# First experts' phase: batched marks, VectorE remainders, and logits with tokens as the moving operand

**Profile.** One profiled execution on the slowest core, in us unless ns is written; L12 is line 12 of the kernel. 1 busy time (PEld: TensorE's weight loads), 2 busy tenths in 40 slices (PEclk: granted clock), 3 DMA queues, 4 the chain that ended last, 5 costly groups with the idle time before them and its releaser, 6 DMA issues.

```text
span 3580.0 us, 51276 instructions
## 1 busy us (share of the span) xinstructions
PE 2778.1 (78%) x17846; PEld 1920.8 (54%) x17846; DVE 2414.7 (67%) x4090; ACT 1790.6 (50%) x4144; POOL 1433.4 (40%) x943
## 2 busy tenths in 40 slices
PE   4778888888888888877668944788888888738990
PEld 2344455544445555444358933566666666527980
DVE  3999899989989999998476554445455455523336
ACT  3566666656666666665325452244453444423435
POOL 2565555556555555554005552112122121241006
PEclk8789898989889998888669965899999999869995
DMA  2033231233333213332223344333443443334224
GB/s 75 30 65 65 63 67 48 52 62 65 71 62 71 57 43 67 68 56 53 38 79 121 120 144 139 78 85 95 93 101 88 100 98 82 88 107 140 76 70 139
DMA packets 303889, 288.41 MB, mean 81 GB/s; under 512 B 78388, under 2 KB 275140, under 8 KB 300564
## 3 DMA queue, kind: packets, MB, share of 16 engines
q1 hardware_dynamic: 290678, 249.72, 29.0%
q0 software_dynamic: 12960, 35.41, 3.4%
HBM read 197.73 MB, written 87.29 MB: 80 GB/s over the span
## 4 chain that ended last, share of the span: by engine, by line
PE 48%; DVE 28%; issue 6%; ACT 5%; DMA 4%; POOL 3%; SPq 1%; DVEq 0%; POOLq 0%; ACTq 0%
DVE hs L487 9%; PE bank L337 6%; PE bank L183 3%; PE bank L175 3%; DVE nmaxC L508 3%; DVE hs L498 2%; DVE topX L1826 2%; PE bank L1745 2%; PE bank L2201 2%; PE bank L2203 2%; PE bank L2202 2%; PE bank L1639 1%; DVE probsC L513 1%; PE bank L1620 1%; PE bank L377 1%
## 5 line engine op out<-in xcount | busy, mean ns | idle before, releaser
L712 POOL TENSOR_TENSOR hs<-u,b_all 128x1024 f32<-128x1024 f32 x256 | 606.6, 2370 | 547.3 <-DVE hs L487 343.8
L487 DVE TENSOR_TENSOR_SCAN hs<-dA,hs 128x1024 f32<-128x1024 f32 x256 | 678.6, 2651 | 65.1 <-ACT dA L586 43.8
L337 PE MATMUL bank<-hs,ident 128*128 128x512 f32 x1024 | 574.2, 690 | 2.0 <-DVE hs L498 2.0
L586 ACT ACTIVATE dA<-delta,w_A_log 128x255 f32<-128x255 f32 x1024 | 433.7, 505 | 82.3 <-DVE hs L487 81.9
L595 ACT ACTIVATE bank<-bank,nmaxC 128x256 f32<-128x256 f32 x512 | 228.0, 445 | 336.9 <-DVE nmaxC L508 336.6
L498 DVE TENSOR_TENSOR hs<-hs,bank 128x1024 f32<-128x1024 f32 x256 | 312.5, 1221 | 25.4 <-DVE hs L487 0.5
L337 PEld LDWEIGHTS bank<-hs,ident 128*128 128x128 f32 x1024 | 202.8, 220 | 168.8 <-issue 155.1
L330 PE MATMUL bank<-bc,consts 96*128 96x256 bf16 x256 | 77.1, 302 | 165.5 <-DVE hs L498 165.1
L508 DVE TENSOR_REDUCE nmaxC<-bank 128x2 f32<-128x512 f32 x256 | 165.4, 685 | 55.2 <-PE bank L290 55.1
L513 DVE TENSOR_TENSOR probsC<-bank,keepT 128x512 f32<-128x512 f32 x256 | 164.3, 683 | 32.6 <-PE bank L298 32.3
L1826 DVE TENSOR_REDUCE topX<-bank 128x3 f32<-128x384 f32 x256 | 129.9, 551 | 78.6 <-PE bank L1610 78.4
(11 more groups left out here) (457 smaller groups left out, 7736.3 us busy)
## 6 DMA issues: line engine op xcount, KB each, us to landing
b_all<-scratch_b SPq DMA_DIRECT2D x64, 512.0 KB, 3.8
sorted_y<-y_tile SPq DMA_DIRECT2D x141, 128.0 KB, 1.7
scratch_q<-q_parts SPq DMA_DIRECT2D x96, 128.0 KB, 2.0
q_packed<-scratch_q SPq DMA_DIRECT2D x96, 128.0 KB, 4.7
scratch_q<-k_parts SPq DMA_DIRECT2D x96, 128.0 KB, 7.1
k_packed<-scratch_q SPq DMA_DIRECT2D x96, 128.0 KB, 5.1
x_tile<-sorted_x SPq DMA_DIRECT2D x71, 128.0 KB, 2.1
ctxT<-in_ctxT SPq DMA_DIRECT2D x32, 256.0 KB, 6.3
```

What stands on the lines that cost most here:

```text
L337: i = nc.tensor.matmul(Y[half].t[:, :], ident[:, :], flat(hs[(g - 1) % 3][:, 2 * half:2 * half + 2, :]), start=state == 0, stop=state == N ...
L487: nc.vector.tensor_tensor_scan(flat(h[:, :, :]), flat(dA[g % 2][:, :, :]), flat(h[:, :, :]), 0.0, ALU.mult, ALU.add).then_inc(S("scanned"), 1)
L586: i = nc.scalar.activation(dA[(g + 1) % 2][:, d, 1:], delta[b % 2][:, d, 1:], ACT.Exp, scale=A[:, d, (g + 1) % NS:(g + 1) % NS + 1])
L712: nc.gpsimd.tensor_tensor(hs[(g + 2) % 3][:, :, :], u[b % 2][:, :, :], b_all[:, (g + 2) % 8, :].unsqueeze(1).broadcast_to([P, DT, T]), ALU ...
```

**Starting point.**

- median of 3: 3578.6 us (3575.33 to 3594.6)
- the profiled execution, its span: 3581.26 us, 3580.0 us
- granted TensorE clock, whole span: 0.868 of full
- 1805 to 1835 us: PE busy 26.21 of 30.00 us, DVE 12.23, ACT 7.16; clock 0.67
- 1860 to 1900 us: PE busy 26.81 of 40.00 us, DVE 35.12, ACT 12.23; clock 0.82
- 1900 to 1925 us: PE busy 21.64 of 25.00 us, DVE 21.46, ACT 18.45, POOL 22.13; clock 1.00
- 1925 to 2090 us: PE busy 157.75 of 165.00 us; clock 0.99

**Computes.**

```python
xf = x.reshape(-1, d)
sh = gelu(xf @ sw1 + sb1) @ sw2 + sb2
logits = xf @ gate_w.T + expert_bias
topv, topi = top_k(logits, 2)
w = softmax(topv)
combine = sum(one_hot(topi, 7) * w[..., None], axis=1)
h = gelu(einsum('td,edh->eth', xf, rw1) + rb1)
out_e = einsum('eth,ehd->etd', h, rw2) + rb2
routed = einsum('te,etd->td', combine, out_e)
return sh + routed
```

**Change tried.** The marks of 8 columns are compared by two wide VectorE operations, and ScalarE multiplies one result by the lane and by the tile number. VectorE writes the remainders of the routed weights. The logits take the gate as weights and the tokens as moving operand; ScalarE copies the result out, and TensorE turns it. The copy of the biases is shared with ScalarE, and the loads are reordered.

```diff
             def vector_marks(self, q):
-                v, N = nc.vector, self.N
+                at, N = slice(8 * q, 8 * q + 8), self.N
+                dve.wait_ge(self.s("weighed_"), 5 * (q - 1))
                 dve.wait_ge(self.s("found_"), q - 1)
-                for j in range(8):
-                    at = slice(8 * q + j, 8 * q + j + 1)
-                    v.tensor_scalar(self.is_lane[q % 2][:, j, :], self.count_b[:, :], self.lane_f[:, at], None, ALU.is_equal)
-                    v.tensor_scalar(self.of[q % 2][:, j, 0, :], self.count_b[:, 0:N], self.tile_f[:, at], self.lane[:, 0:1], ALU.is_equal, ALU.mult)
-                    i = v.tensor_scalar(self.of[q % 2][:, j, 1, :], self.count_b[:, 0:N], self.tile_f[:, at], self.tile_no[:, at], ALU.is_equal, ALU.mult)
-                i.then_inc(self.s("marked_"), 1)
+                nc.vector.tensor_tensor(self.is_tile[q % 2], self.counting[:, 0:N].unsqueeze(1).broadcast_to([P, 8, N]),
+                                        self.tile_f[:, at].unsqueeze(2).broadcast_to([P, 8, N]), ALU.is_equal).then_inc(self.s("marked_"), 1)
+                nc.vector.tensor_tensor(self.is_lane[q % 2], self.counting[:, :].unsqueeze(1).broadcast_to([P, 8, P]),
+                                        self.lane_f[:, at].unsqueeze(2).broadcast_to([P, 8, P]), ALU.is_equal).then_inc(self.s("marked_"), 1)
+
+            def scalar_marks(self, q):
+                act.wait_ge(self.s("place_dma_"), 32)
+                act.wait_ge(self.s("marked_"), 2 * q + 1)
+                act.wait_ge(self.s("found_"), q - 1)
+                of, is_tile = self.of[q % 2], self.is_tile[q % 2]
+                nc.scalar.activation(of[:, :, 0, :], is_tile, ACT.Copy, scale=self.lane[:, 0:1]).then_inc(self.s("weighed_"), 1)
+                for j in range(4):
+                    nc.scalar.activation(of[:, 2 * j:2 * j + 2, 1, :], is_tile[:, 2 * j:2 * j + 2, :], ACT.Copy,
+                                         scale=float(4 * q + j)).then_inc(self.s("weighed_"), 1)
...
-                for b in range(BATCH):
-                    yield "l", b
-                    if b % 4 == 3:
-                        yield "c", b // 4
-                        if b < BATCH - 1:
-                            yield "s", b // 4
+                for b in range(BATCH + 1):
+                    if real(b):
+                        yield "l", b
+                    if b % 2 == 0 and b > 0:
+                        yield "t", b // 2 - 1
+                    if b % 4 == 0 and b > 0:
+                        yield "c", b // 4 - 1
+                        if real(b):
+                            yield "s", b // 4 - 1
...
-                        for tt in range(TT):
-                            for c in range(FT):
-                                at = 8 * (2 * (i % 4) + tt)
-                                m = nc.tensor.matmul(k.t[:, at:at + E0], tokens[:, i, c, tt * P:(tt + 1) * P], gate0[:, c, :],
-                                                     start=c == 0, stop=c == FT - 1)
+                        for c in range(FT):
+                            m = nc.tensor.matmul(k.t[0:E0, at:at + T], gate0[:, c, :], tokens[:, i, c, :], start=c == 0, stop=c == FT - 1)
                         m.then_inc(S("logits_m"), 1)
+                    if what == "t":
...
+                        for j in range(4):
+                            at = 8 * (4 * (i % 2) + j)
+                            m = nc.tensor.transpose(k.t[:, at:at + E0], logits_T[i % 2][:, j * P:(j + 1) * P], ident[0:E0, 0:E0])
+                        m.then_inc(S("logits_turned"), 1)
...
-                v.tensor_copy(biases[:, :, :, :], biases_raw).then_inc(S("bias_high"), 1)
+                v.tensor_copy(biases[:, 0, :, :], biases_raw[:, 0, :, :]).then_inc(S("bias_high"), 1)
...
                         v.tensor_copy(w2_hi[:, i, :, :], w2_raw[:, w_at[i] % 4, :, :]).then_inc(S("w2_high0"), 1)
+                        if i != E0:
+                            low(w2_lo[:, i, :, :], w2_raw[:, w_at[i] % 4, :, :], w2_hi[:, i, :, :], "w2_low0", ("w2_high0", w_at[i] + 1))
+                            low(w1_lo[:, i, :, :], w1_raw[:, w_at[i] % 4, :, :], w1_hi[:, i, :, :], "w1_low0", ("w1_high0", w_at[i] + 1))
...
             def scalar_program():
+                act.wait_ge(S("bias_dma"), 32)
+                nc.scalar.activation(biases[:, 1, :, :], biases_raw[:, 1, :, :], ACT.Copy).then_inc(S("bias_high2"), 1)
                 for what, i in start():
+                    if what == "marks":
+                        places.scalar_marks(i)
+                    if what == "l" and i % 2:
+                        act.wait_ge(S("logits_m"), i + 1)
+                        act.wait_ge(S("logits_turned"), i // 2 - 1)
+                        nc.scalar.activation(logits_T[i // 2 % 2], LOGITS[i // 2 % 2].t[0:E0, :], ACT.Copy).then_inc(S("logits_out"), 1)
...
             def gpsimd_program():
                 nc.gpsimd.memset(biases_raw, 0.0).then_inc(S("bias_blank"), 1)
-                for what, i in start():
-                    if what == "w":
-                        n = w_at[i] + 1
-                        pool.wait_ge(S("w1_high0"), n)
-                        nc.gpsimd.tensor_tensor(w1_lo[:, i, :, :], w1_raw[:, w_at[i] % 4, :, :], w1_hi[:, i, :, :].bitcast(FP32), ALU.subtract).then_inc(S("w1_low0"), 1)
-                        pool.wait_ge(S("w2_high0"), n)
-                        nc.gpsimd.tensor_tensor(w2_lo[:, i, :, :], w2_raw[:, w_at[i] % 4, :, :], w2_hi[:, i, :, :].bitcast(FP32), ALU.subtract).then_inc(S("w2_low0"), 1)
+                pool.wait_ge(S("w1_high0"), 1)
+                nc.gpsimd.tensor_tensor(w1_lo[:, E0, :, :], w1_raw[:, 0, :, :], w1_hi[:, E0, :, :].bitcast(FP32), ALU.subtract).then_inc(S("w1_low0"), 1)
+                pool.wait_ge(S("w2_high0"), 1)
+                nc.gpsimd.tensor_tensor(w2_lo[:, E0, :, :], w2_raw[:, 0, :, :], w2_hi[:, E0, :, :].bitcast(FP32), ALU.subtract).then_inc(S("w2_low0"), 1)
```

More of the change, by code:

```diff
@@ L878, in __init__ @@
                 self.expert, self.expert_i = new("expert", [1, N]), new("expert_i", [1, N], I32)
-                self.counting, self.count_b, self.tile_no, self.lane = (new(n, shape, dt) for n, shape, dt in (
-                    ("counting", [P, P], FP32), ("count_b", [P, P], BF16), ("tile_no", [P, K], FP32), ("lane", [P, 1], FP32)))
+                self.counting, self.lane = (new(n, shape, dt) for n, shape, dt in (
+                    ("counting", [P, P], FP32), ("lane", [P, 1], FP32)))
                 if marks is None:
-                    marks = new("marks", [P, 2, 8, P + 2 * N], BF16)
+                    marks = new("marks", [P, 2, 8, P + 3 * N], BF16)
                 self.is_lane = [marks[:, i, :, 0:P] for i in range(2)]
+                self.is_tile = [marks[:, i, :, P + 2 * N:] for i in range(2)]
                 self.of = [marks[:, i, :, P:P + 2 * N].rearrange("p j (s n) -> p j s n", s=2) for i in range(2)]
@@ L888, in loads @@
                 return ((self.counting[:, :], a["counting"][:, 0:P].partition_broadcast(P).rearrange("p a n -> p (a n)")),
-                        (self.tile_no[:, :], a["counting"][:, P:P + ROWS * 2].partition_broadcast(P).rearrange("p a n -> p (a n)")),
                         (self.lane[:, :], a["lanes"]))
@@ L956, in vector_tables @@
                 v, table, each = nc.vector, self.s("table_"), [1, self.N, self.E]
-                dve.wait_ge(self.s("place_dma_"), 48)
-                v.tensor_copy(self.count_b[:, :], self.counting[:, :])
+                dve.wait_ge(self.s("place_dma_"), 32)
                 v.tensor_tensor(self.past[:, :, :], self.counting[0:1, 0:self.N].unsqueeze(2).broadcast_to(each),
@@ L983, in tensor_find @@
                     k.free = self.s("index_"), 1
-                pe.wait_ge(self.s("marked_"), q + 1)
+                pe.wait_ge(self.s("marked_"), 2 * q + 2)
+                pe.wait_ge(self.s("weighed_"), 5 * q + 5)
                 for j in range(8):
@@ L1000, in retire @@
                 retire({name + self.pre: last for name, last in (
-                    ("begun_", 1), ("picked_", 2), ("ranked_", 1), ("place_", 15), ("table_", 3), ("marked_", 8),
-                    ("found_", 8), ("tokens_", 1), ("index_", 2), ("place_dma_", 48))})
+                    ("begun_", 1), ("picked_", 2), ("ranked_", 1), ("place_", 15), ("table_", 3), ("marked_", 16), ("weighed_", 40),
+                    ("found_", 8), ("tokens_", 1), ("index_", 2), ("place_dma_", 32))})
         def second_phase():
@@ L1034, in second_phase @@
             x = [x_tiles[:, i, :] for i in range(4)]
+            logits_T = [x_tiles[0:E0, 2 * i:2 * i + 2, :].rearrange("e a n -> e (a n)") for i in range(2)]
             x_split, h_split = ([[part[:, :, 0:P] for part in parts] for parts in both] for both in (xs, hs))
@@ L1044, in second_phase @@
             got = [raw[:, e, k, :] for raw in (w1_raw, w2_raw) for e in range(4) for k in range(FT)]
```

(62 more changed lines are left out.)

**Estimate beforehand.** Up to the first gathered tile a relay between VectorE, ScalarE and TensorE binds, in the marks VectorE alone. Gains of 10 (marks), 5 (gathers) and 2 us (logits, biases) sum to 17 off 3578.6: 3561.5 us, range 3551 to 3571.

**Effect.** The kernel now needs 0.79% less time.

The changed kernel took 3558.34 us (median of 7, 3541.97 to 3569.35). Seven runs of the kernel before, among them the three shown above, had a median of 3587.06 us. The ratio is 0.9921, with a 95% interval of 0.9898 to 0.9944: 28 us less, 20 to 37 within the interval. The profiled execution has a span of 3540.7 us; it is the shortest of the seven.

What follows compares the result with a forecast made beforehand.

Steps and rivals of the forecast that it cites:

- The marks: Longest part before the first gathered tile: wide VectorE comparisons, weighing on ScalarE; 31 us instead of 41, 10 us gained.
- ScalarE sets the end of the marks: In the marks, ScalarE's weighing, shared steps and waits for TensorE end after 31 us, VectorE's work about 21 us.
- The gathers: Row gathers no longer queue behind GpSimd's routed remainders; TensorE goes on when ScalarE's shared steps end; 5 us gained.
- Logits and biases: Start of the phase: denser logits raise the clock, splitting the bias copy gives 1 us; 2 us gained in all.
- The tile loop: The tile loop, like the other phases, was to stay as it is.

**Why the prediction was right.**

The forecast was 3561.5 us, 17 us less than 3578.6, within 3551 to 3571; 3558.34 was measured. The direction is right. That the time came out within 3 us is in part luck: the ratio gives 28 us less (20 to 37), more than the 17 that were forecast, and 3578.6 was the median of three runs of the kernel before, where seven gave 3587.06. Of the terms one was too small by 7 us, one right in size, and one came to nothing.

The terms are read in one trace of each kernel, from the issue of the last store in front of this phase to the issue of the phase's own last store. The phase went from 394.0 to 369.9 us, 24.1 less.

**The marks (10 us forecast, 16.7 measured).** This is the main cause of the gain. The marks are the 0/1 matrices that find each row's token; a step writes those of eight columns. Before, VectorE wrote a step with 24 small operations, and from the first mark to the last search product it was busy for 41.90 of 41.90 us. Two wide comparisons a step, with ScalarE multiplying, cut that stretch to 25.22 us. Put into the kernel before by themselves, the new marks made it 17.5 us faster (ratio 0.9951, interval 0.9930 to 0.9972). This term was mis-sized. The forecast had VectorE right (0.75 and 1.2 us for the two comparisons; 732 and 1215 ns measured). It laid 2.1 to 2.4 us a step on ScalarE for the multiplications, 2.7 us for each of four shared-expert steps and a microsecond of waiting in each, and took 31 us as the sum, just under the 31.6 to 34 that these terms give. The multiplications took 1.7 us a step, and a round of two steps with the shared expert's work 6.79 us, where the forecast's terms give 7.9 to 8.5.

**ScalarE sets the end of the marks (forecast).** This step failed in its reading too. ScalarE was busy for 20.65 of the 25.22 us, its waits of 1.2 us a round were for VectorE's comparisons and not for TensorE, and the chain of a round goes through both engines. With the multiplications moved to VectorE, so that it does all of the marks, the stretch took 24.29 us and the kernel 3553.62 us, no slower. The same 560-element product is 349 ns on VectorE and 764 ns on ScalarE, between bf16 tiles. In "Trainium Architecture — The Big Picture", section "The five engines, in one table", the Trainium skill says that simple arithmetic per element is up to about three times faster on VectorE; the trace agrees, with 2.2 times at 560 elements and 1.7 at 140. The gain is that of fewer and wider operations, not of a second engine.

**The gathers (5 us forecast, 5.8 measured to the turn of the third gathered tile).** Right in size. With the remainders of the routed weights back on GpSimd the phase was 4.7 us longer. With VectorE keeping them and GpSimd's first gather held back until the last was written, the way from the read-out of the search to the first tile took 28.7 us instead of 25.9. So the rows are there early, as forecast, and that is worth 2.8 us. The rest lies in the lost tail of remainders and in the shared expert's steps, which took 3.1 us each after 3.7 before; the forecast had 3.4. TensorE, not ScalarE as forecast, now sets this stretch (28.72 of 30.60 us busy, at full clock). One row was misread: the landing at 1927.5 us is that of the second gather, issued at 1924.79. The first tile, gathered from 1923.28 on, was turned at 1926.31, after TensorE had been idle for 2.4 us.

The forecast did not name why VectorE could take 14 more operations at no cost: next to GpSimd's subtractions its cast took 1355 ns, and without them 420. In "SBUF — State Buffer", section "SBUF: two separate sides", the Trainium skill describes one port pair that the two engines share and hold for whole instructions. The trace agrees in that a long VectorE operation ends shortly after GpSimd's (1906.55 and 1906.27 us, with the remainders on GpSimd); no run here separates the port from other reasons.

**Logits and biases (2 us forecast, 0 measured).** The picks of the experts began 47.1 us into the phase, before and after. Two effects cancel. The clock rose as forecast, from 0.67 to 0.97 of full, though not with more busy time, which fell from 26.21 of 30.00 us to 20.96 of 28.00. The new logits alone gained 2.5 us at the picks with the old start of the phase, and 4.3 with the new one. The new order of loads and the split copy of the biases, for which 1 us of gain was counted, lost as much; with the old start put back the phase was 3.1 us shorter, in one execution. This is the step that was wrong in sign. The first product of the shared expert came 2.8 us later than before: the biases landed 2.0 us later, behind loads of tokens, and the split cost 0.8 us more, as its second subtraction fell together with one of GpSimd's.

**The tile loop (unchanged by forecast).** Behind the third tile another 1.4 us were gained, which is no more than the grain named below.

**What the runs cannot say.** The phase explains 24.1 us, and the ratio 28 with 20 to 37 around it. The code outside the phase is the same in all eight traces and took 3170.8 to 3199.8 us, the least in the changed kernel. That spread is as large as the gain, and its cause stays open. For the smaller parts the totals are no evidence, and the comparison rests on the phase alone, in one trace of each kernel. The ends of the picks in three kernels with the same code up to there differ by 1.5 us from the changed one's at most, so 1.5 us is the grain of these readings.

**What to carry to other kernels.**

Where one engine is full of operations on 70 to 128 elements, first make them wide, and only then ask for another engine; try the plain version, with all of it on the one engine, as well. When work moves from one engine to another, look at how long the operations around it become, not only at what the move adds. Before splitting an operation over two engines or reordering loads, ask what the pieces will now run beside. Read small parts from a common event in the traces, when the rest of the program varies by more than the part is worth.

**What the runs showed of the hardware.**

- Two engines at once: next to GpSimd's 1.6 us subtractions, VectorE's 128x512 float32 cast took 1355 ns instead of 420, and its 128x512 subtraction 1304 instead of 684.
- TensorE can be busy and still not be given its clock. In a stretch of logits products of 7 moving columns, with the shared expert's of 256 between them, it was busy for 28.93 of 33.00 us and granted 0.60; with the same logits moving 256 columns it was busy for 20.96 of 28.00 us and granted 0.97.
- Wide operations on VectorE: a comparison over 128x1024 elements took 1215 ns and one over 128x560 took 732, where a comparison and product over 128x70 took 288. A subtraction over one row of 4096 elements took 4.42 us.
- Of two subtractions over 2048 elements of one row the first took 2.28 us. The second took 3.34, and GpSimd was subtracting until 1.2 us after its start (1800.52 to 1801.73); GpSimd's own subtraction, which had begun beside the first, took 2.85 us, and its next one 1.66.
